# Attention steps on Trainium2: projection passes dealt out anew over a pair's nine steps, and a narrower wait for ScalarE's fifth exponential

## The edit

The sixteen projection passes of a pair are dealt to its steps k = 0 to 8 as (3, 4, 2, 0, 1, 1, 2, 2, 1), where it was (3, 3, 0, 0, 2, 2, 2, 2, 2). With scores, weighing and band, the steps then hold 5, 5, 5, 5, 5, 4, 5, 5, 4 passes, where it was 5, 4, 3, 5, 6, 5, 5, 5, 5; the sum is 43 in both. ScalarE's exponential of g4 waits for the `weigh` call of g0 alone, where it waited for all that TensorE weighs in step 3 (g0, g1, g2 and the band).

```diff
-FILLED = (3, 3, 0, 0, 2, 2, 2, 2, 2)
+FILLED = (3, 4, 2, 0, 1, 1, 2, 2, 1)
...
-    weighed, half_filled = sem("weighed"), sem("half_filled")
+    weighed, half_filled, first_weighed = sem("weighed"), sem("half_filled"), sem("first_weighed")
...
                 if g == 4:
-                    a.wait_ge(weighed, 7 * p + 2)
+                    a.wait_ge(first_weighed, p + 1)
                 a.activation(pbuf[g % 4], src, AF.Exp).then_inc(e_done, 1)
...
                     for g in own:
                         inst = weigh(p - (k == 0), g, k % 2 == 1 or k == 0)
+                        if k == 3 and g == 0:
+                            inst.then_inc(first_weighed, 1)
```

## The program it belongs to

```python
xn = layernorm(x)                       # x: 8 x 4096 x 1024, one batch element per core
q, k, v = xn @ q_w, xn @ k_w, xn @ v_w  # 16 heads of 64
q = q * sigmoid(unity_scale)
scores = q @ k.T / sqrt(64)
allowed = (j % 4 == 0) | (abs(i - j) <= 8)
attn = softmax(where(allowed, scores, -inf)) @ v
attn = attn @ o_w + o_b
# feed-forward: xr, xk mix xn with the previous row
ffn = sigmoid(xr @ W_r) * (square(relu(xk @ W_k)) @ W_v)
out = x + attn + ffn
```

## Baseline

| | |
|---|---|
| time, median of 2 runs | 1326.78 us (1320.18 to 1333.37) |
| the profiled execution | 1321.79 us; slowest core's span 1320.2 us |
| all cores' spans | 1306.2 to 1320.2 us, granted clock 0.976 to 0.982 |
| PE busy, 0 to 680 us | 612.76 us |
| PE / ACT busy, 960 to 1060 us | 100.00 / 89.68 us, granted clock 1.00 |
| PE / ACT busy, 1230 to 1290 us | 55.23 / 54.13 us, granted clock 1.00 |
| ACT's exponential (L680) idle until PE L849, 700 to 1250 us | 45.4 us, 56 times |

### Profiler output for the unedited kernel

The page is one execution under the profiler, slowest core; times in us unless marked ns, Lnnn a source line. Parts: engine busy times, 40 slices in busy tenths (PEclk is TensorE's granted clock), DMA queues, the critical chain, the costliest instruction groups (busy, mean ns, idle before and its releaser), DMA issues.

```text
span 1320.2 us, 26743 instructions; the slowest of 8 cores (1306.2 to 1320.2 us)
## 1 busy us (share of the span) xinstructions
PE 1223.3 (93%) x9344; PEld 592.0 (45%) x9344; DVE 641.3 (49%) x1027; ACT 768.5 (58%) x982; POOL 171.7 (13%) x191
## 2 busy tenths in 40 slices
PE   2578999999999999999788999999999999999895
PEld 1233444444444444444344455545555555554352
DVE  6522837475655648344223444544454454454443
ACT  1221424343333324241279989888989989889991
POOL 3101212030112121102100100101010010100000
PEclk9798999999999999999889999999999999999997
DMA  8992616161525343265361454545445354442233
GB/s 199 191 178 83 218 49 212 57 215 52 193 75 176 108 150 134 112 152 177 108 124 33 105 133 115 115 117 134 109 133 137 90 139 131 119 109 82 85 118 128
DMA packets 97074, 168.26 MB, mean 127 GB/s; under 512 B 41398, under 2 KB 52662, under 8 KB 95668
## 3 DMA queue, kind: packets, MB, share of 16 engines
q0 software_dynamic: 27648, 86.50, 25.3%
q1 hardware_dynamic: 69300, 80.06, 21.0%
HBM read 123.02 MB, written 57.93 MB: 137 GB/s over the span
## 4 chain that ended last, share of the span: by engine, by line
PE 85%; DMA 7%; ACT 3%; issue 2%; DVE 1%; another core or an unknown queue 1%; POOL 1%; SPq 0%; DVEq 0%; ACTq 0%; POOLq 0%
PE ps L700 39%; PE ps L838 17%; PE ps L777 14%; PE ps L827 9%; DMA W<-v_w 3%; ACT W L680 2%; PE ps L849 2%; DMA B<-W 2%; DMA B<-x 1%; PE ps L899 1%; PE ps L759 1%; PE ps L691 1%; PE ps L820 1%; DMA y_scr<-B 1%
## 5 line engine op out<-in xcount | busy, mean ns | idle before, releaser
L680 ACT ACTIVATE W<-ps 128x1024 bf16<-128x1024 f32 x512 | 500.6, 1024 | 63.7 <-PE ps L849 56.1
L700 PE MATMUL ps<-W,B 128*128 128x512 bf16 x1536 | 338.7, 382 | 28.4 <-DMA W<-v_w 14.0
L838 PE MATMUL ps<-W,vs 64*128 64x512 bf16 x2048 | 315.9, 380 | 6.9 <-DVE obrep L551 3.1
L700 PEld LDWEIGHTS ps<-W,B 128*128 128x128 bf16 x1536 | 150.4, 98 | 211.3 <-issue 35.7
L700 PE MATMUL ps<-B,W 128*128 128x512 bf16 x1024 | 228.5, 382 | 4.2 <-DMA W<-k_w 4.2
L700 PEld LDWEIGHTS ps<-B,W 128*128 128x128 bf16 x1024 | 100.1, 98 | 123.8 <-issue 8.1
L838 PEld LDWEIGHTS ps<-W,vs 64*128 64x128 bf16 x2048 | 97.2, 94 | 93.2 <-issue 52.9
L777 PE MATMUL ps<-B,W 64*128 64x512 bf16 x896 | 132.1, 376 | 0.0
L777 PE MATMUL ps<-W 64*128 64x512 bf16 x896 | 132.0, 376 | 0.0
L654 ACT ACTIVATE B<-ps 128x512 f32<-128x512 f32 x64 | 38.2, 597 | 153.8 <-PE ps L700 150.8
L827 PE MATMUL ps<-B,kts 64*128 64x512 bf16 x512 | 102.3, 382 | 8.9 <-ACT W L680 6.1
(11 more groups left out here) (80 smaller groups left out, 1023.1 us busy)
## 6 DMA issues: line engine op xcount, KB each, us to landing
B<-x SPq DMA_DIRECT2D x64, 512.0 KB, 6.4
y_scr<-B POOLq DMA_DIRECT2D x32, 512.0 KB, 3.6
B<-y_scr POOLq DMA_DIRECT2D x32, 512.0 KB, 6.1
out<-B POOLq DMA_DIRECT2D x32, 512.0 KB, 3.9
B<-inv_scr SPq DMA_DIRECT2D x124, 128.0 KB, 4.5
v_scr<-B SPq DMA_DIRECT2D x24, 384.0 KB, 2.3
B<-v_scr POOLq DMA_DIRECT2D x27, 324.0 KB, 6.0
xnT_scr<-B SPq DMA_DIRECT2D x8, 1024.0 KB, 10.9
```

The lines of the kernel that those rows point to most:

```text
L680: a.activation(pbuf[g % 4], src, AF.Exp).then_inc(e_done, 1)
L700: inst = pe.matmul(bank(group_bank(n)), weights(i), moving(i), start=(i == 0), stop=(i == 7))
L838: inst = pe.matmul(bank(4 + h), vs[rows, g * 1536 + pr * 192 + 64 * h: g * 1536 + pr * 192 + 64 * h + 128], pbuf[g % 4][rows, h * 512:(h + ...
```

## Forecast, written ahead of the run

TensorE was taken to bound projection pairs (9.29 + 0.12 + 0.33 = 9.74 us), ScalarE the others. Savings of 5 and 6 us, with a small allowance, made 12 us off about 1321: 1309 us, range 1292 to 1323.

## Measured

Change in run time: -0.76%.

The changed kernel took 1315.73 us (median of 29 runs, 1308.54 to 1321.38) against 1327.25 us (28 runs) for the kernel before. The ratio is 0.9924, 95% interval 0.9902 to 0.9946: 0.8% faster, and well under 2%. The ratio is taken over the runs in the fast state alone, the two medians over all. The profiled execution had a span of 1305.9 us on its slowest core, against 1320.2 us.

What follows compares the result with a forecast made beforehand.

Steps and rivals of the forecast that it cites:

- The period of a pair with projection: TensorE in the attention stage: 9.29 us of passes plus waits of 0.12 and 0.33 make 9.74 us, 0.09 less than 9.83.
- a wait in step 4: TensorE in step 4 waits for step 3's weighing, one pass of scores behind the band matmuls; stays, 0.12 us a pair.
- the change of halves: Between projection passes 8 and 9 in step 0, no longer hidden by scores and weighing: about 0.33 us a pair.
- ScalarE's idle time: Wait before ScalarE's fifth exponential, 0.72 us with projection, 0.82 without; the narrower wait removes it.
- The late starts in steps 5, 2 and 3: TensorE gaps: narrower wait removes step 5's late start, fuller step 2 hides the evacuation wait; no separate sizes given.
- Pairs without projection: Eight pairs where ScalarE sets the pace, period 9.24 us: each loses about 0.75 us, 6 us in all.
- The two terms: Attention stage: 56 pairs with projection save 5 us, eight pairs without projection save 6 us.
- for evened-out steps: Attention stage: a little more gain allowed from evened-out steps, bringing the total saving to 12 us.
- The level: Whole run: 12 us off a run of about 1321 us gives 1309 us.
- take a finished projection out of its bank later: Rival: costlier change of halves and step 4 waiting for VectorE's evacuation, 0.3 us more a pair, about 1326 us; no own chance.
- a free change of halves: Rival in step 0: no cost between passes 8 and 9, gain near 30 us, about 1290 us; no own chance given.

## Afterwards

### Why the prediction was right, and where it was off

**The main cause.** The narrower wait of ScalarE earned the time, and the new deal of the projection passes gave a little of it back. ScalarE's fifth exponential of a pair now waits until TensorE has weighed the first group, not until it has weighed three groups and the band. With the narrower wait alone the kernel ran at 0.9913 of the time before (0.9876 to 0.9951); with the new deal alone at 1.009 (1.0053 to 1.0128), so slower; with both at 0.9924 (0.9902 to 0.9946). A pair of heads is worked in nine steps, with 43 passes of TensorE, 16 of them for a projection, in 56 of the 64 pairs. Such a pair takes 9.83 us before, 9.69 with the wait alone, 10.14 with the deal alone, 9.74 with both. A pair without projection takes 9.24 us before and 8.57 us with the narrower wait, alone or with the deal. So 56 pairs gained 0.09 us each and eight 0.67 us each, 5.0 and 5.4 us, 10.4 us in all. That the deal gives something back rests on the traces (9.74 against 9.69 us, 3 us in 56 pairs); the timed intervals overlap.

The deal's own cost is a standstill of TensorE for 0.33 us a pair. The 16 projection passes are two sets of eight, and between the eighth and the ninth the two halves of the array change places. The new deal puts passes 8, 9 and 10 side by side in step 0, and the ninth waits for the eighth to have ended. In return it closes the 0.17 us by which step 2's weighing, and the 0.08 us by which step 3, started late. With one projection pass of the changed kernel moved from step 2 to step 8, scores and a weighing stand between passes 8 and 9; the pair then takes 9.42 us and the kernel 0.9797 of the time before (0.9714 to 0.9881).

**The period of a pair with projection: right.** The prediction's period was 9.74 us: 43 passes of 0.216 us, 0.12 us for a wait in step 4 and 0.33 us for the change of halves. The trace after shows 9.74 us, and both gaps in their places: three passes that fill 0.65 us take 0.98 us at the change of halves, and in step 4 the weighing starts 0.33 us after the scores, where a pass is 0.216. The 0.33 us had been carried over from the wait for the band's eight small matmuls, to a wait for a pass of two large ones. That this held has a reason that the prediction did not give: the records of both groups last 0.40 us, and in both cases the waiting work starts about 0.55 us after the awaited group started.

The Trainium skill bears on the pieces. In TensorE: Matmul & The Clock Gate, section Back-to-back issue gap, it gives about 216 ns as the isolated gap between two matmuls of 512 columns at 2.4 GHz. The trace agrees for a pass, two such matmuls side by side on the two halves of the rows: five passes take 1.08 us, 0.216 us each, at a granted clock of 1.00. Its section Single matmul latency gives (398 + N)/2.4 ns, 379 ns for 512 columns, for a matmul on the full array; the records here, on half of the rows, have a median of 376 ns. The difference of latency and gap, an estimate of 0.16 us from these two sections, is about half of the standstill. The other half is read less surely: the waiting pass starts some 0.15 us after the recorded end of the awaited one (0.55 less 0.40 us), and the profile models the ends of matmuls.

**ScalarE's idle time: right for the pace, not to the letter.** The prediction said that it goes. The wait for the band is gone, but ScalarE in a pair with projection still waits 0.27 us at the fifth exponential and for scores elsewhere, 30.7 us in all from 700 to 1250 us where it had been 45.4 us. It costs nothing: with TensorE's gaps closed, in the kernel that takes 9.42 us a pair, ScalarE follows at TensorE's pace.

**The late starts in steps 5, 2 and 3: right, though one was not named.** The prediction said that the narrower wait removes the late start of step 5, and that the fuller step 2 hides the wait for VectorE's copies of the finished sums. Before, step 5 started 0.15 us late and step 2's weighing 0.17 us. With the wait alone the first gap is gone and the second stays. The second hangs on the passes between the last weighing of a pair and the weighing in step 2 of the next: with nine there it is gone, with eight it is 0.17 us, in the kernel before and again when a pass was moved out of step 0. Step 3's 0.08 us had no term of its own; the sum took it as gone, and it is.

**Pairs without projection: the size was a little off.** 0.75 us each was forecast, from idle time of 0.82 us; the period fell from 9.24 to 8.57 us, 0.67 us, since 0.17 us of the wait stayed: ScalarE reaches the fifth exponential before the weighing of the first has ended. The prediction's own words held the better number: it let that exponential start about three passes earlier, and three passes are 0.65 us. On eight pairs that is 0.6 us.

**The sum and the level.** The two terms made 11 us and the forecast 12, with an allowance "for evened-out steps" that no row carried; the rows give 10.4 us and the ratio 10 us. The level was further off: 1309 us was forecast against a median of 1315.73 us. That step took the profiled execution (about 1321 us) as the starting point, while the median of before is 1327 us, and the two timed runs known beforehand had a median of 1326.78 us. The difference of 6 us is nearly all of the miss.

**The rivals.** The prediction feared that VectorE would take a finished projection out of its bank later and so make step 4 wait. It did not show: the band matmuls of step 4 start at 1001.59 and its projection pass at 1001.81, without a gap; VectorE had ended at 1001.45. It also said that a free change of halves would bring near 30 us. With it hidden and the sums' copies covered, 0.9797 is 27 us on 1327 us, but four timed runs leave 16 to 38 us; the rows of the pairs give 56 x 0.41 = 23 us, and about 0.6 us for each of the eight others, 28 us in all.

### What to carry to other kernels

Where an engine must wait for its own earlier instruction, put independent work between the two, and count what the wait costs when a rearrangement takes that work away: here one position of a pass was worth 0.33 us in each of 56 pairs, 18 us, more than the change's whole gain of 10. An even count of work per step says little when the slack of the waits inside the steps isn't counted too; list each wait with the passes that stand ahead of it, and check every one of them again for each new deal (the run that moved a pass out of step 0 hid one wait and bared another, 0.33 us won and 0.17 lost). And take the level of a forecast from the median of the runs, the change alone from the trace.

### What the runs showed of the hardware

A wait of TensorE for one of its own 64x512 matmuls cost 0.33 us with nothing between, the same in the changed kernel and in the one with the new deal alone; the wait for the band's 64x128 matmuls with one pass between cost 0.12 us in all runs. With two passes between, scores and a weighing, the first of these waits cost nothing that shows: three projection passes behind them took 0.64 us. ScalarE's exponentials last 1.02 us each, but where their inputs are ready they start 0.90 to 0.94 us apart (1227.75 to 1228.65; five in 4.75 us), so the records of two neighbours overlap on one engine. Nine of them took 8.40 us in a pair without projection, less than the 9.29 us of TensorE's passes in the other pairs.
